# State-space groups: decay bounds, chunk-to-chunk part and normalisation computed by other instructions

## The edit

- The 16 subtract-and-clamp instructions of DVE per pair become two `max` instructions over 128x1024; ACT then takes the exponential with scale -1 and each column block's own bias, in 16 instructions of 128x128 where there were four of 128x512. The cumulative sums are stored with the other sign for it.
- The part from the first chunk is no longer a product with an eviction (`scale_off`) and an addition (`add_off`) on DVE. POOL multiplies the broadcast growth rows by C·B (`weigh_off`, in place of `decayed_inputs`), and PE adds that product into the same PSUM bank as the diagonal part. The growth rows are broadcast whole to all 128 partitions. The freed bank makes two banks for the two halves of `y`. `xdec` is made by DVE from the bank that holds the turned inputs.
- The square moves from POOL to ACT, and POOL keeps the sum.
- rstd is applied as the per-partition factor of the residual addition, behind the output projection, and no longer to the gated tiles; the PE products that turned it into rows, and DVE's `scale_tile`, are gone. `dt`, the state factor and the skip weight carry a factor of 16 (`YS`) for it.
- Weighing writes in place of the decays; waits and credits follow.

```diff
-                for e in range(2):
-                    sp.dma_start(grow_k[k][64 * e:64 * e + 64, :],
-                                 grow_rows[n if isinstance(n, int) else ds(n, 1), e]
-                                 .rearrange("t -> t" if isinstance(n, int) else "a t -> (a t)")
-                                 .partition_broadcast(64)).then_inc(grow_landed[k], 16)
+                sp.dma_start(grow_k[k][:, :, :], grow_rows[n if isinstance(n, int) else ds(n, 1)]
+                             .rearrange("e t -> (e t)" if isinstance(n, int) else "a e t -> (a e t)")
+                             .partition_broadcast(P)).then_inc(grow_landed[k], 16)
...
-            def from_state(n, k):
-
-                pe.wait_ge(xdec_done, n + 1 + CREDIT)
-                pe.wait_ge(off_scaled, n + CREDIT)
-                for b in range(NB):
-                    last = nc.tensor.matmul(b_x[:, b * P:(b + 1) * P], xdec[k][:, b, :], cb_off[:, b, :],
-                                            start=True, stop=True)
-                last.then_inc(off_ready, 1)
...
-                pe.wait_ge(skip_added, n * 2 + h + CREDIT)
+                pe.wait_ge(skip_added, n * 2 + h - 1 + CREDIT)
+                pe.wait_ge(xdec_done, n * 2 + h + 1 + CREDIT)
+                pe.wait_ge(goff_done, n * 2 + 2 + CREDIT)
                 pe.wait_ge(g_done, n * 4 + 2 * h + 2 + CREDIT)
                 for t in range(4):
+                    b, later = 2 * h + t // 2, t % 2 == 1
                     for e in range(2):
-                        last = nc.tensor.matmul(b_y[64 * e:64 * e + 64, t * P:(t + 1) * P],
-                                                xdt[k][:, 4 * h + t, 64 * e:64 * e + 64],
-                                                g_t[e][:, t * P:(t + 1) * P], start=True, stop=True)
+                        rows = slice(64 * e, 64 * e + 64)
+                        last = nc.tensor.matmul(b_y[h][rows, t * P:(t + 1) * P], xdt[k][:, 4 * h + t, rows],
+                                                acum_k[k][:, e, (4 * h + t) * P:(4 * h + t + 1) * P],
+                                                start=True, stop=not later)
+                    if later:
+                        for e in range(2):
+                            rows = slice(64 * e, 64 * e + 64)
+                            last = nc.tensor.matmul(b_y[h][rows, t * P:(t + 1) * P], xdec[k][:, b, rows],
+                                                    grow_k[k][:, e, b * P:(b + 1) * P], start=False, stop=True)
                 last.then_inc(y_ready, 2)
...
-                pe.wait_ge(rstd_done, g + 1)
-                pe.wait_ge(off_scaled, g * GP + GP + CREDIT)
-                for t in range(TT):
-                    last = nc.tensor.matmul(b_rstd[t // 4][:, (t % 4) * P:(t % 4 + 1) * P],
-                                            rms[:, t:t + 1].to_broadcast([P, P]), m.ident[:, :], start=True, stop=True)
-                last.then_inc(rstd_ready, 1)
...
             def decays(n, k):
+                act.wait_ge(bounded, n * 2 + 2)
                 for u in range(4):
-                    act.wait_ge(diff_done, n * 4 + u + 1 + CREDIT)
-                    a = acum_k[k][:, u % 2, (u // 2) * HALF:(u // 2 + 1) * HALF]
-                    nc.scalar.activation(a, a, ACT.Exp).then_inc(decay_done, 1)
+                    h, e = u // 2, u % 2
+                    for t in range(4):
+                        a = acum_k[k][:, e, (4 * h + t) * P:(4 * h + t + 1) * P]
+                        col = AC_ + 2 * (4 * h + t) + e
+                        last = nc.scalar.activation(a, a, ACT.Exp, scale=-1.0, bias=steps_k[k][:, col:col + 1])
+                    last.then_inc(decay_done, 1)
+
+            def square(g, j, h):
+                n = g * GP + j
+                act.wait_ge(gate_done, n * 2 + h + 1 + CREDIT)
+                act.wait_ge(sq_done, n * 2 + h - 1 + CREDIT)
+                alone(act, m.held)
+                nc.scalar.activation(sq[h][:, :], gated[:, ds(j, 1), h * HALF:(h + 1) * HALF]
+                                     .rearrange("p a t -> p (a t)"), ACT.Square).then_inc(squared, 1)
...
+                if not first:
+                    square(g, j - 1, 1)
                 if not ahead:
+                    square(g, j, 0)
...
                     decays(n + 1, 1 - k)
+                    square(g, j, 0)
...
+                nc.scalar.activation(rms[:, :], b_t[:, 0:TT], ACT.Sqrt,
+                                     scale=SQ_S / (YS * YS * (INTER // GROUPS)), bias=eps_out[:, 0:1]
+                                     ).then_inc(sd_done, 1)
...
-                    dve.wait_ge(xdec_done, n - 1 + CREDIT)
+                nc.vector.tensor_tensor(
+                    xdec[k][:, 2 * h:2 * h + 2, :].rearrange("p b (e c) -> p b e c", e=2),
+                    b_hs[h][:, :].rearrange("p (b z e c) -> p b z e c", b=2, z=2, e=2)[:, :, 0],
+                    steps_k[k][:, DEC_ + 4 * h:DEC_ + 4 * h + 4].rearrange("p (b e) -> p b e", e=2).unsqueeze(3)
+                    .to_broadcast([P, 2, 2, 64]), ALU.mult).then_inc(xdec_done, 1)
                 nc.vector.tensor_tensor(
                     xdt[k][:, 4 * h:4 * h + 4, :].rearrange("p t (e c) -> p (t e) c", e=2),
                     b_hs[h][:, :].rearrange("p (t c) -> p t c", c=64),
                     steps_k[k][:, DT_ + 8 * h:DT_ + 8 * h + 8].unsqueeze(2).to_broadcast([P, 8, 64]),
                     ALU.mult).then_inc(xdt_done, 1)
...
-            def differences(n, k):
+            def bound(n, k):
 
...
-                for u in range(4):
-                    h, e = u // 2, u % 2
-                    for t in range(4):
-                        col = AC_ + 2 * (4 * h + t) + e
-                        a = acum_k[k][:, e, (4 * h + t) * P:(4 * h + t + 1) * P]
-                        last = nc.vector.tensor_scalar(a, a, steps_k[k][:, col:col + 1], 0.0, ALU.subtract, ALU.min)
-                    last.then_inc(diff_done, 1)
+                own = steps_k[k][:, AC_:AC_ + 16].rearrange("p (t e) -> p e t", e=2)
+                for e in range(2):
+                    a = acum_k[k][:, e, :].rearrange("p (t l) -> p t l", l=P)
+                    nc.vector.tensor_tensor(a, a, own[:, e, :].unsqueeze(2).to_broadcast([P, TT, P]), ALU.max
+                                            ).then_inc(bounded, 1)
 
             def skip(n, k, h):
                 dve.wait_ge(y_ready, n * 4 + 2 * h + 2 + CREDIT)
...
-            def scale_off(n, k):
-                dve.wait_ge(off_ready, n + 1 + CREDIT)
-                dve.wait_ge(grow_landed[k], (n - k) * 16 + 32)
-                dve.wait_ge(y_full, n * 2 + CREDIT)
-                nc.vector.tensor_tensor(off_s[:, :, :].rearrange("p b l -> p (b l)"), b_x[:, :], grow_k[k][:, :],
-                                        ALU.mult).then_inc(off_scaled, 1)
-
-            def add_off(n, h):
-                dve.wait_ge(off_scaled, n + 1 + CREDIT)
-                dve.wait_ge(skip_added, n * 2 + h + 1 + CREDIT)
-                second = y[h][:, :].rearrange("p (b c l) -> p b c l", b=2, c=2)[:, :, 1, :]
-                nc.vector.tensor_tensor(second, second, off_s[:, 2 * h:2 * h + 2, :], ALU.add).then_inc(y_full, 1)
 
...
-                scale_off(n, k)
-                add_off(n, 0)
...
-                    differences(n + 1, 1 - k)
+                    bound(n + 1, 1 - k)
...
-                dve.wait_ge(sd_done, g + 1)
-                nc.vector.reciprocal(rms[:, :], rms[:, :]).then_inc(rstd_done, 1)
-                scale_tile(g, 0)
...
                 split_tile(g, 0)
+                split_tile(g, 1)
+                dve.wait_ge(sd_done, g + 1)
+                nc.vector.reciprocal(rms[:, :], rms[:, :]).then_inc(rstd_done, 1)
+                dve.wait_ge(rstd_done, g + 1)
                 for t in range(TT):
-                    if t + 1 < TT:
-                        scale_tile(g, t + 1)
+                    if 0 < t < TT - 1:
...
-                    nc.vector.scalar_tensor_tensor(m.x[:, t, :], b_out[t % 2][:, :], OUT_S, m.x[:, t, :],
+                    nc.vector.scalar_tensor_tensor(m.x[:, t, :], b_out[t % 2][:, :], rms[:, t:t + 1], m.x[:, t, :],
                                                    ALU.mult, ALU.add).then_inc(out_added, 1)
 
-            def scale_tile(g, t):
-
-                dve.wait_ge(rstd_ready, g + 1)
-                dve.wait_ge(sq_done, g * 16 + 16 + CREDIT)
-                cols = slice(t * P, (t + 1) * P)
-                nc.vector.tensor_tensor(gated[:, :, cols], gated[:, :, cols],
-                                        b_rstd[t // 4][:, (t % 4) * P:(t % 4 + 1) * P].unsqueeze(1)
-                                        .to_broadcast([P, GP, P]), ALU.mult
-                                        ).then_inc(out_scaled, 1)
...
-                nc.vector.scalar_tensor_tensor(gated_p[t % 2][1][:, :, :], gated[:, :, t * P:(t + 1) * P], XS,
```

(99 more changed lines are left out.)

45 lines of the change are left out of this document (20 added, 25 removed).

## What the kernel has to compute

```python
xch = hs * dt;  A_cum = cumsum(dt * A) within a chunk
L = exp(segsum(A_dt))                       # exp(A_cum[l] - A_cum[s]) for s <= l
Y_diag = einsum('bzlhn,bzshn,bhzls,bzshp->bzlhp', C, B, L, xch)
states = einsum('bzlhn,bhzl,bzlhp->bzhpn', B, exp(A_cum[-1] - A_cum), xch)
Y_off  = einsum('bzlhn,bzhpn,bhzl->bzlhp', C, prev_states, exp(A_cum))   # second chunk only
y = (Y_diag + Y_off + hs * D) * silu(gate)
var = mean(y * y) over the 1024 channels of a group
out = (y * rsqrt(var + 1e-5) * norm_w) @ out_proj_w.T
```

## Where the time went without the edit

| | before |
|---|---|
| time, median of 3 runs | 3055.9 us (3053.59 to 3056.0) |
| span of the profiled execution, its own time on the page | 3053.9 us |
| PE busy, whole span | 2747.6 us (90%) |
| DVE busy | 2242.5 us (73%) |
| ACT busy | 1860.5 us (61%) |
| POOL busy | 1574.0 us (52%) |

### One profiled run, no edit

How to read it: one execution, slowest core, us unless ns; L and a number is a source line. 1 busy time by engine, 2 the same in 40 slices (tenths; PEclk the granted TensorE clock), 3 DMA queues, 4 the chain that set the end, 5 groups by cost and what they waited for, 6 DMA issues and landing times. The chain is left out here.

```text
span 3053.9 us, 62177 instructions
## 1 busy us (share of the span) xinstructions
PE 2747.6 (90%) x19032; PEld 1664.2 (54%) x19032; DVE 2242.5 (73%) x3690; ACT 1860.5 (61%) x2969; POOL 1574.0 (52%) x1650
## 2 busy tenths in 40 slices
PE   6899999999999998548898998998989989999967
PEld 3466666666666665225555555555555555555543
DVE  3577777677776674449969879789698797896964
ACT  2599999999999994136535545455365454553531
POOL 2266666666666663107717447267175472671751
PEclk7799999999999999779999999999999999999978
DMA  3100000000000000222303213223033131231311
GB/s 77 59 17 21 21 16 21 16 21 21 16 21 16 21 27 1 21 83 98 124 24 127 86 58 106 62 86 117 27 123 100 54 111 62 86 107 37 111 39 42
DMA packets 166143, 174.17 MB, mean 57 GB/s; under 512 B 58256, under 2 KB 123792, under 8 KB 157904
## 3 DMA queue, kind: packets, MB, share of 16 engines
q1 hardware_dynamic: 166096, 173.59, 18.1%
HBM read 166.27 MB, written 7.27 MB: 57 GB/s over the span
## 5 line engine op out<-in xcount | busy, mean ns | idle before, releaser
L667 POOL TENSOR_TENSOR probs_l<-probs,probs_h 128x512 f16<-128x512 f32 x512 | 591.9, 1157 | 433.3 <-ACT probs_h L827 433.3
L868 DVE TENSOR_REDUCE neg_max<-bank 128x2 bf16<-128x512 f32 x512 | 339.8, 683 | 218.6 <-PE bank L706 214.7
L1098 PE MATMUL bank<-xT_hi,w_in_h 128*128 128x512 f16 x1152 | 447.8, 389 | 28.3 <-DVE conv L1399 28.3
L1098 PE MATMUL bank<-xT_lo,w_in_h 128*128 128x512 f16 x1152 | 446.6, 388 | 0.0
L1098 PE MATMUL bank<-xT_hi,w_in_l 128*128 128x512 f16 x1152 | 444.4, 386 | 0.0
L1399 DVE SCALAR_TENSOR_TENSOR conv<-bank,chan,conv 128x510 f32<-128x510 f32 (+2 forms) x480 | 351.2, 744 | 56.1 <-ACT conv L1264 27.5
L1425 DVE TENSOR_SCALAR acum_slot<-acum_slot,steps_slot 128x128 f32<-128x128 f32 x1024 | 367.9, 435 | 0.0
L827 ACT ACTIVATE probs_h<-probs 128x512 f16<-128x512 f32 x512 | 322.5, 630 | 25.8
L1573 POOL TENSOR_TENSOR g_t<-acum_slot,cb_diag 128x512 f32<-128x512 f32 x256 | 330.4, 1312 | 12.9 <-PE bank L1138 10.4
L1555 POOL COPY steps_slot<-steps 128x40 f32 (+1 forms) x64 | 13.9, 217 | 600.5 <-DVE xdt L1410 599.6
L822 ACT ACTIVATE probs<-bank 128x512 f32<-128x512 f32 x512 | 300.4, 587 | 5.0 <-POOL probs_l L667 1.1
(11 more groups left out here) (258 smaller groups left out, 6486.8 us busy)
## 6 DMA issues: line engine op xcount, KB each, us to landing
acum_slot<-acum_rows SPq DMA_DIRECT2D x64, 1024.0 KB, 4.9
in_raw<-_L_attn_b_in_proj_w_dram SPq DMA_DIRECT2D x128, 256.0 KB, 4.4
rope_raw<-in_L_attn_a_Wq_rope_dram SPq DMA_DIRECT2D x64, 256.0 KB, 2.9
out_raw<-L_attn_b_out_proj_w_dram SPq DMA_DIRECT2D x64, 256.0 KB, 4.8
grow_slot<-grow_rows SPq DMA_DIRECT2D x128, 128.0 KB, 5.0
in_raw_first<-_L_attn_b_in_proj_w_dram SPq DMA_DIRECT2D x16, 256.0 KB, 4.8
content_slot<-qc_rows SPq DMA_DIRECT2D x64, 48.0 KB
x_resid<-in_L_attn_a_x_dram SPq DMA_DIRECT2D x1, 2048.0 KB, 10.5
```

The costliest lines, as they stand in the source:

```text
L667: nc.gpsimd.tensor_tensor(probs_p[u][1][:, :, :].rearrange("p t q -> p (t q)"), probs[u % 2][:, :], probs_p[u][0][:, :, :].rearrange("p t ...
L868: nc.vector.tensor_reduce(neg_max[u % 4][:, :], s_bank[u % 2][:, :] .rearrange("p (t k) -> p t k", t=2), AX.X, ALU.max, negate=True).then_ ...
L1098: last = nc.tensor.matmul(b_proj[h][:, :], x, w, start=i == 0, stop=i == len(passes) - 1)
```

## On the chip

The kernel now needs 3.0% less time.

The changed kernel takes 2962.1 us (median of 4, 2961.5 to 2963.0) against 3054.7 us for the kernel before (median of 4): a ratio of 0.9696, with a 95% interval of 0.9683 to 0.9710. The span of the profiled execution is 2959.2 us; in it PE is busy 91%, DVE 64% (73% before), ACT 70% (61%), POOL 54% (52%).

The account below looks back on a forecast made before the run. It took DVE to set the pace of a state-space step, with PE idle meanwhile; saving 1.5 us over 64 steps gives 96 us, hence 2960 us against 3054.7 us before, range 2905 to 3025 us.

Parts of the forecast that it names:

- DVE sets the pace; PE stands before the pair's first product because POOL is let go by DVE: State-space steps: DVE runs nearly back to back and releases POOL's weighing late, so PE stands 1.88 us.
- The loop then goes from the weight cut on ACT through exponentials, first tap and taps to PE: State-space step after the change: this chain through ACT back to PE, with PE losing about 0.5 us a step.
- PE loses about 0.5 us in a step instead of 2 us, over 64 steps: 96 us: State-space steps: PE's loss falls by 1.5 us in each of 64 steps, 96 us in all.
- The tail gives little, as PE is dense there: Tail: little gain expected because PE is dense there; no size given.
- About 5 us freed on DVE in a step: DVE in a step: loses 6.03 us of differences and two 0.93 us additions, gains two maxima and two small products.
- Two maxima of 1.2 us each: DVE in a step: two new maxima of 128x1024, each priced at some 1.2 us like another instruction that size.
- Sixteen exponentials, about 5 us: ACT in a step: sixteen exponentials of 128x128, priced from four in 1.28 us, about 5 us.
- PE can give back at most 125 us: State-space stage: PE idle at most 16 us per 210 us stretch, some 125 us over eight groups.

Follow-up runs that it names:

- the best version: Changed kernel with first half's square later, growth-row weighings earlier, tail exponentials spread over four output tiles, half a step's exponentials between the first taps: 2894.9 us.

## Review

### Why the prediction was right

The main cause of the 92.6 us is that DVE stopped setting the pace of the state-space steps. The six steps between the first and the last of each group fell from 18.13 us in the mean of all eight groups to 16.60 us, which is 73 us over 48 steps. A step now ends on ACT's chain (weight cut, exponentials, square, first tap, taps), with POOL's close below it: with one square moved out of ACT's chain the step fell further, to 16.10 us.

- *DVE sets the pace; PE stands before the pair's first product because POOL is let go by DVE.* Right. In one middle step DVE is busy 17.50 of 18.02 us before and 12.77 of 16.62 us after, while PE's own work stays at 15.8 us; POOL is now busy 14.17 us and ACT 13.86 us:

```profile
1866.38:1884.40 18.02, 15.82 (x109) 9.52 (x108) 17.50 (x34) 10.67 (x15) 13.57 (x13) 1.00 0.34 111
1805.26:1821.88 16.62, 15.80 (x118) 9.44 (x117) 12.77 (x19) 13.86 (x29) 14.17 (x11) 1.00 0.40 142
```

  The first line is of the kernel before, the second of the kernel after; behind the length of the stretch stand the busy times of PE, PEld, DVE, ACT and POOL. With the two maxima alone put into the old kernel, which takes work from DVE and gives it to ACT, the step fell to 17.0 us.
- *The loop then goes from the weight cut on ACT through exponentials, first tap and taps to PE.* Right, and shown by two edits: with one square of 0.6 us moved out of that loop the kernel took 2934.6 us, and with half the exponentials moved behind the first of the two first taps, on top of that and of two other edits of order, the step fell from 16.10 to 15.68 us and the kernel from 2916.0 to 2894.9 us.
- *PE loses about 0.5 us in a step instead of 2 us, over 64 steps: 96 us.* The sum was right, and in part by luck. The 1.5 us a step is what the steps gained (1.53 us in the mean; PE's two waits in one middle step are 2.20 us together before and 0.82 us after), but only 48 of the 64 steps gained so. The other 21 us of the 94.7 us between the spans came from where the prediction expected little: 11.8 us from the last step to the end, 5.9 us in the first steps, last steps and tails of the seven groups before, and 3.6 us ahead of the first step, which is within what that stretch varies by.
- *The tail gives little, as PE is dense there.* Right for seven tails: the first step, the last step and the tail together fell by 0.6 us a group, and by 2.1 us in the first. Wrong for the last: 126.4 us from the last step to the end became 114.6 us. There PE has no next group to multiply, and the chain from the sums through rstd, its turning by PE, scaling and cutting stood open. With rstd alone moved in the old kernel the stretch took 120.5 us, and with the squares alone back on POOL in the changed kernel 120.7 us, so both parts had a share in it.
- *About 5 us freed on DVE in a step.* Right, by errors that cancel. In one step before, 8.99 us of DVE's work is what goes, where the prediction counted 6.03 us of differences and two additions of 0.93 us; the eviction (`off_scaled`, 0.68 us) was left out, and the additions took 1.39 and 0.89 us:

```profile
1866.38 0.68 DVE L1439 TENSOR_TENSOR off_scaled<-bank,grow_slot 128x512 f32<-128x512 f32 x1
1867.19 1.39 DVE L1446 TENSOR_TENSOR y<-y,off_scaled 128x256 f32<-128x256 f32 x1
1868.50 6.03 DVE L1425 TENSOR_SCALAR acum_slot<-acum_slot,steps_slot 128x128 f32<-128x128 f32 x16
...
1877.02 0.89 DVE L1446 TENSOR_TENSOR y<-y,off_scaled 128x256 f32<-128x256 f32 x1
```

  What comes in is 3.44 us of maxima and two products of 0.41 us, so 4.7 us are freed.
- *Two maxima of 1.2 us each.* Too low: they take 3.44 us in a step. The price came from an instruction of the same size with one operand in PSUM, which took 1209 to 1222 ns throughout. A maximum reads SBUF alone and is 1215 ns at its shortest and 2304 ns at its longest: for the first pair of a group, when POOL is idle, the two take 2.36 us, as priced, and beside POOL's work 3.44 us.
- *Sixteen exponentials, about 5 us.* Right: 4.78 us. The Trainium skill ("ScalarE: Activation LUTs", section "What ACT_TABLE_LOAD costs") gives an ACTIVATE with a bias pointer about 280 ns plus 0.833 ns per element, and back-to-back ones an overlap of about 93 ns, by which sixteen of 128 elements would take 4.8 us, an estimate; the trace agrees.
- *PE can give back at most 125 us.* Too low: the best version, with work moved in the order of ACT and POOL and none removed, gave back 159 us. Idle time of PE in a middle stretch (16 us of 210) leaves out the time lost at the lower clock (the mean there is 0.98) and the last group's tail (13 us in the best version); how much each makes up was not measured.

The prediction counted what each part takes from DVE. It did not ask whether fewer parts would do, and it put at nothing what POOL's and DVE's instructions do to each other. With the old differences put back the kernel took 2959.1 us, no more than with all parts; with only the squares back on POOL 2987.9 us; with both put back 3077.7 us, slower than the kernel before. In that last kernel five or six POOL products run beside most differences, where it is mostly three or four with the squares on ACT, and the differences take 8 to 9 us instead of 6.4 us. The single parts put into the old kernel gave 29 us (maxima) and 14 us (rstd). What moving the first chunk's part from DVE to POOL and PE is worth by itself is not shown, since no run left it out of the changed kernel.

### What to carry to other kernels

When one engine holds the pace, price the change by the chain that will hold it next: of about five microseconds freed on DVE (83% busy of a 205 us group before, 66% of 194.5 us after, over eight steps) a step kept 1.5, since ACT's and POOL's chains ended just below. Then walk that new chain for work that needn't stand on it; moving a square, two weighings, half of a step's exponentials and those of the tail in program order, with no work removed, was worth another 2.3% together, though the weighings moved alone gained nothing (2967.7 us). A part that costs nothing to undo alone is not idle: undo two together before calling either superfluous.

### What the runs showed of the hardware

DVE and POOL slow each other when both work over SBUF, in whole instructions and not in proportion. One 128x128 difference takes 270 ns at its shortest, 276 ns in the median and 1316 ns at its longest in the kernel before, so that the longest is 1.05 us over the shortest, most of a POOL product of 1.28 us. In that kernel as many of the sixteen are long (over 1 us) as POOL products run beside them, in all 64 pairs: with POOL idle, for the first pair of a group, none is and the sixteen take 3.22 us; in the usual step three are and they take 6.03 us. In versions that put more of POOL's work there, four lengthened ones make 7.35 us and six 8.6 to 9.3 us. So an estimate from these rows is about 1 us of DVE for each POOL product beside such a chain: (6.03 - 3.22) / 3, or (7.35 - 3.22) / 4. The other way round, POOL's gating and sum, 1.28 us each, take 1.87 and 2.25 us beside the maxima.

The Trainium skill ("SBUF — State Buffer", section "Who interferes with whom") says that a DVE instruction with two SBUF inputs, as the maxima are, contends with a GpSimd instruction that reads SBUF. It says further that a DVE instruction in a mode with two ports contends with GpSimd for a shared pair of ports, which whoever issues first holds for its whole instruction. The durations agree with both; which mode the differences ran in no trace shows. That the lock is the cause was not tried by itself: no run took the operands out of SBUF.

In the steps of the kernel before, PE's clock fell behind long waits of PE, but not behind each of them. Behind the wait of 1.93 us in the first of these rows, the products of 128x512 run at the lower of the two levels,

```profile
1897.15 1.09 PE L1138 MATMUL bank<-g_t,xdt 128*64 128x128 f32 x16 [1.93 <-POOL g_t L1573]
1898.56 0.59 PE L1098 MATMUL bank<-xT_hi,w_in_h 128*128 128x512 f16 x1 [0.32 <-DVE conv L1399]
1898.94 0.63 PE L1098 MATMUL bank<-xT_lo,w_in_h 128*128 128x512 f16 x1
```

0.63 us instead of 0.38 us, at a granted clock of 0.50 from 1898.6 to 1901.4 us, which is the 1.2 GHz of the two levels. One step earlier PE had waited 1.88 us and the products behind it still took 0.38 us. In the middle groups the clock fell behind the second such wait in a row, in the first two groups once behind the third and once behind the fifth, so the length of one wait alone does not decide it; what does is not shown. In the middle groups every third step is of this kind and takes 19.65 us. It costs little while DVE holds the pace: the next step takes 17.0 us, and the three steps together 54.7 us, where three of 18.05 us would take 54.2 us. After the change the stretches between the tails show a clock of 1.00 and steps of equal length.
